# The order of the column tiles in the values products of a transformer block

### Which function is being tuned?

```
ada = c @ W_ada + b_ada;  shift1, scale1, gate1, shift2, scale2, gate2 = split(ada, 6)
h = layernorm(x) * (1 + scale1) + shift1
Q, K, V = (h @ W + b).reshape(B, N, 16, 8) for (Wq, bq), (Wk, bk), (Wv, bv)
attn = softmax(einsum('bqhd,bkhd->bhqk', Q, K) / sqrt(8))
x = x + gate1 * (einsum('bhqk,bkhd->bqhd', attn, V).reshape(B, N, 128) @ Wo + bo)
h = layernorm(x) * (1 + scale2) + shift2
return x + gate2 * (gelu(h @ W1 + b1) @ W2 + b2)
```

### What was edited?

In `values` the loops over b and g change places: b, which picks the column tile, becomes the innermost loop and g the one around it. The 32 matmuls are the same, and the signal stays on the last of them.

```diff
@@ -472,8 +472,8 @@
                 if n:
                     pe.wait_ge(attn_ready, n)
                 for j in range(2):
-                    for b in range(Q4):
-                        for g in range(HQ):
+                    for g in range(HQ):
+                        for b in range(Q4):
                             o = j * OW + g * Q4 * VW
                             last = nc.tensor.matmul(ps_o[b * N:(b + 1) * N, o:o + Q4 * VW],
                                                     probT[n % 2][:, j, g * P + b * N:g * P + (b + 1) * N],
```

### What does the profiler show before the change?

One profiled execution on the slowest core, in us unless ns is written; L12 is line 12 of the kernel. 1 busy time (PEld: TensorE's weight loads), 2 busy tenths in 40 slices (PEclk: granted clock), 3 DMA queues, 4 the chain that ended last, 5 costly groups with the idle time before them and its releaser, 6 DMA issues.

```text
span 167.4 us, 5414 instructions
## 1 busy us (share of the span) xinstructions
PE 155.6 (93%) x2135; PEld 117.4 (70%) x2135; DVE 139.6 (83%) x314; ACT 115.6 (69%) x188; POOL 100.4 (60%) x104
## 2 busy tenths in 40 slices
PE   5977879996999999999999999999999999999991
PEld 4743458675778777868767777778688778868870
DVE  4998997295799799999899999898898996939674
ACT  2888585864784783776686726986869778868960
POOL 8599992590482590570842874969725798963200
PEclk9999999999999999999999999999999999999999
DMA  4940551174554644565336230000020201202203
GB/s 129 291 131 2 118 116 36 19 107 125 92 117 92 94 103 83 80 141 88 61 73 95 35 74 4 2 4 2 0 63 4 63 25 37 63 0 67 63 24 101
DMA packets 13542, 11.82 MB, mean 71 GB/s; under 512 B 1855, under 2 KB 11342, under 8 KB 13518
## 3 DMA queue, kind: packets, MB, share of 16 engines
q1 hardware_dynamic: 12286, 10.50, 29.0%
q10 hardware_dynamic: 1232, 0.98, 2.1%
HBM read 3.35 MB, written 2.10 MB: 33 GB/s over the span
## 4 chain that ended last, share of the span: by engine, by line
PE 73%; POOL 11%; DVE 6%; issue 3%; ACT 2%; DMA 2%
PE ps_o L478 15%; PE ps_p L464 11%; PE ps_s L454 10%; PE ps_b L496 4%; PE ps_x L402 3%; POOL rstd L273 3%; PE ps_q L409 3%; PE ps_q L412 3%; PE ps_q L410 2%; POOL h_lo L321 2%; POOL xn L305 2%; PE ps_b L502 2%; POOL xn L299 2%; PE ps_k L412 2%; PE ps_b L491 2%
## 5 line engine op out<-in xcount | busy, mean ns | idle before, releaser
L765 ACT ACTIVATE probT<-ps_p 128x512 f32<-128x512 f32 x32 | 19.1, 598 | 23.5 <-PE ps_p L464 23.4
L317 POOL TENSOR_TENSOR hT<-hT,adaT 128x512 f32<-128x512 f32 x15 | 17.4, 1159 | 25.7 <-DVE hT L901 25.4
L966 DVE TENSOR_TENSOR hid_lo<-hid,hid_hi 128x512 fp32r<-128x512 f32 x32 | 25.4, 802 | 7.4 <-ACT hid L791 7.3
L478 PEld LDWEIGHTS ps_o<-vexp,probT 128*32 128x32 f32 x1024 | 23.3, 110 | 9.0 <-issue 6.5
L478 PE MATMUL ps_o<-vexp,probT 128*32 128x36 f32 x1024 | 25.2, 199 | 0.0
L321 POOL TENSOR_TENSOR h_lo<-hT,h_hi 128x512 fp32r<-128x512 f32 x14 | 18.2, 1302 | 10.7 <-ACT h_hi L779 10.7
L917 DVE TENSOR_REDUCE smax<-ps_s 128x32 f32<-128x1024 f32 x16 | 19.6, 1222 | 4.3 <-PE ps_s L454 4.2
L454 PE MATMUL ps_s<-kexp,qT 64*32 64x256 f32 x512 | 18.1, 382 | 3.6 <-issue 2.0
L464 PE MATMUL ps_p<-ident,prob 128*128 128x128 f32 x128 | 20.3, 281 | 1.1 <-ACT probT L765 1.0
L464 PEld LDWEIGHTS ps_p<-ident,prob 128*128 128x128 f32 x128 | 14.0, 140 | 9.6 <-issue 8.0
L924 DVE TENSOR_TENSOR sdif<-ps_s,smax 128x1024 f32<-128x1024 f32 x16 | 19.6, 1222 | 0.5
(11 more groups left out here) (169 smaller groups left out, 362.9 us busy)
## 6 DMA issues: line engine op xcount, KB each, us to landing
kexp<-kTm SPq DMA_DIRECT2D x53, 64.0 KB, 2.4
vexp<-vx SPq DMA_DIRECT2D x32, 72.0 KB, 2.4
x_sb<-in_x_dram SPq DMA_DIRECT2D x7, 256.0 KB, 4.2
out_dram<-x_sb SPq DMA_DIRECT2D x7, 256.0 KB, 2.3
w_sb<-in_L_cond_W_dram SPq DMA_DIRECT2D x2, 256.0 KB, 3.3
x_sb<-in_x_dram SPq DMA_DIRECT2D x2, 128.0 KB, 2.9
wada_sb<-in_L_cond_W_ada_dram ACTq DMA_DIRECT2D x1, 256.0 KB, 4.3
kexp<-kTm ACTq DMA_DIRECT2D x3, 64.0 KB, 2.6
```

Of the source, the lines that this page charges most:

```text
L317: pool.tensor_tensor(h, h, ada(SHIFT2 if u >= NS else SHIFT1, u % NS), ALU.add).then_inc(h_ready, 1)
L478: last = nc.tensor.matmul(ps_o[b * N:(b + 1) * N, o:o + Q4 * VW], probT[n % 2][:, j, g * P + b * N:g * P + (b + 1) * N], vexp[p][:, :, ((n ...
L765: nc.scalar.activation(probT[n % 2][:, j, :], ps_p[:, :], ACT.Copy).then_inc(probT_ready, 1)
L966: nc.vector.tensor_tensor(hid_lo[:, c, :], hid[:, c, :], hid_hi[:, c, :], ALU.subtract).then_inc(hid_lo_ready, 1)
```

### How long did it take before?

| | us |
|---|---|
| median of 3 runs | 170.46 |
| lowest, highest | 170.15, 172.23 |
| the profiled execution's own time | 169.36 |
| its span (first to last instruction) | 167.4 |
| PE busy | 155.6 (93%) |
| PEld busy | 117.4 (70%) |
| DVE busy | 139.6 (83%) |
| ACT busy | 115.6 (69%) |
| POOL busy | 100.4 (60%) |

### What was predicted before the run?

PE was taken to bound the kernel up to 66.69 us, then DVE with 5.5% of room. Terms 0.85 + 2.2 + 2.2 + 1.0 = 6.25 us off 169.36 gave 163.2, times 1.0065 164.2 us, range 162.0 to 167.4.

### What happened to the run time?

New time over old: 0.9637, so faster.

| | before | after |
|---|---|---|
| median, us | 170.35 (4 runs) | 164.69 (4 runs) |
| lowest, highest | 170.15, 172.23 | 163.84, 165.08 |
| ratio of the times | | 0.9637, 95% interval 0.956 to 0.9715 |
| span of the profiled execution | 167.4 | 162.7 |

The kernel became 3.6% faster: 164.69 us for a forecast of 164.2, inside the range of 162.0 to 167.4. The two spans differ by 4.7 us, the medians by 5.66.

A forecast was written before the change was run, and what follows sets the result against it.

The forecast's parts named there:

- Step 1: One values product: four column tiles abreast take 0.65 us in place of 1.50, a gain of 0.85 us per product.
- step 3: Two periods, 43.65 to 66.69 us: first product of each pays 0.24, second 0.85; 2.2 us gained (1.7 to 2.2).
- step 2: Start-up, 24.8 to 43.65 us: values(0) moves the key chain, values(1) and values(2) run in its shadow; 0.85 us gained.
- step 4: Three periods, 64.31 to 98.42 us: DVE's idle time and L893's wait give 2.2 us gained (1.0 to 3.0).
- step 5: End of attention, 98.42 to 114 us: values(14) pays about 0.4, values(15) 0.6; 1.0 us gained (0.3 to 1.5).
- Rival A: Products already run at a fixed, order-independent rate of starts, so nothing is gained: 170.5 us; chance 0.11.
- rival D: Each change of tile exposes the new tile's start, adding 10.7 us on PE: 181 us; chance 0.05.
- B: Only two column tiles of 128 rows run abreast, 1.14 us a product: 166.5 us; chance 0.08.
- the 25 ns: The Trainium skill's floor from start to start of any matmul: 1.6 us a values product, so no gain.
- Rival E: DVE or the eight key DMAs hold the second half, step 4 and step 5 give nothing: 167.4 us; chance 0.05.
- C: PE is all that counts and the full 13.6 us come through: 156.8 us; chance 0.03.

The follow-up runs named there:

- run 5: Changed kernel, but column tiles 0 and 1 alternate over all g, then tiles 2 and 3; 165.24 us, ratio 0.9717.
- run 8: Kernel before, with 16 DVE statistics instructions of the second layernorm cut from 128 to 8 columns; 170.39 us, ratio 1.0011.
- run 9: Changed kernel, with the old order in values(1) and values(2) alone; 163.31 us, ratio 0.9556.
- run 2: Changed kernel, with the old order kept in the first three products; 164.06 us, ratio 0.9612.
- run 1: The changed kernel once more, unaltered; 165.64 us, ratio 0.9683.
- run 3: The new order only in the first three products, the old order elsewhere; 171.10 us, ratio 1.0025.
- run 6: Changed kernel, but each column tile gets four records per visit in place of two; 165.12 us, ratio 0.9694.
- run 7: Changed kernel, with 16 DVE statistics instructions of the second layernorm cut from 128 to 8 columns; 164.69 us, ratio 0.9673.
- run 10: The changed kernel once more, unaltered, in the rounds of run 9; 164.61 us, ratio 0.9579.
- run 11: Changed kernel without L893 and its twin L1000, so epsilon is left out of both layernorms; 163.83 us, ratio 0.9622.
- run 12: Changed kernel without L893 and its twin L1000, and with the 16 DVE statistics instructions cut to 8 columns; 165.09 us, ratio 0.9715.
- run 4: Changed kernel, with eleven idle PE matmuls in the wait before the scores of tile 2; 164.86 us, ratio 0.9663.
- the seven: The traces of run 1, run 2, run 4, run 7, run 9, run 11 and run 12; V(7) to V(13) takes 31.03 to 31.10 us.

### Why the prediction came out, step by step

The total came out at a ratio of 0.9637 for 0.963. Step 1 was near in size (0.65 for 0.71) and right in reason, and so was step 3; step 2 missed in size and sign; step 4 had its size for a reason that fell; step 5 was too small and left out the product that paid.

**Step 1, one product.** Forecast 0.65 us, measured 0.71. Rival A (a fixed rate of starts) and rival D (each change of tile costs) are out; B (two tiles abreast) would have given 1.14, and with two tiles even run 5 gave 0.90. The rule of the Trainium skill, TensorE: Matmul & The Clock Gate, "Part 3: Packing small matmuls — row/col tiling", by which a weight load overlaps matmuls in flight only when the row group differs, does not hold for this kernel: 1024 loads of 109 ns on equal rows were busy for 10.8 us in all, side by side with matmuls busy for 12.6. An average of 0.71 us / 64 = 11 ns from record to record is also under the 25 ns that the prediction weighed beside rival A.

**Step 2, the start-up.** Forecast a gain of 0.85, measured a loss of 1.36. The chain that I had found is right: from V(0) to the key product it was 28.14 - 24.82 = 3.32 us before and 28.25 - 25.74 = 2.51 after, a gain of 0.81, and from there to the scores another 0.24 (11.73 and 11.49). Two things were missing. V(0) itself came 0.92 later. This has nothing to do with the order, since run 8 with the old order has 24.71, run 9 with the new order in V(0) 24.84, and run 2 with the old order in V(0) 25.61; the profiled execution of before was an early one, and this is part of why the spans differ by less than the medians. And I forecast that the wait would grow to 3 us but gave that no price, though in the profiled execution behind it the clock fell to 1.2 GHz and 3.78 us of work took 5.27: 1.49 us. The sum is -0.92 + 0.81 + 0.24 - 1.49 = -1.36. Of nine traces with a wait of 2.59 us or more (the changed kernel, runs 1, 3, 5, 6, 7, 10, 11 and 12) six have the fall and three (3, 11 and 12) don't; of those with a wait of at most 1.8 us (before, 2, 4, 8, 9) none has it. The Trainium skill says on the same page, "Part 1: The HAM clock gate (the "warmup" mystery)", that the hardware's look at PE's activity runs free of the kernel, so that the outcome varies from run to run; the twelve executions of run 3 agree.

**Step 3, two periods.** Forecast 2.2, measured 2.06. ACT took the transposed probabilities 3.25 us behind V(5), as I had read from before (3.27); ACT in order of time after:

```profile
58.66 0.58 ACT L765 ACTIVATE probT<-ps_p 128x512 f32<-128x512 f32 x1
```

The period from 55.41 is 10.58 us long, for which I had said 10.4. The reason held: of two shorter products one is paid and the other mostly not. With the measured product the prediction's own sum is 2 x (0.79 + 0.24) = 2.06; the miss of 0.14 is the 0.85 taken for 0.79.

**Step 4, three periods.** Forecast 2.2, measured 2.40, yet the step failed in its reason. I had taken DVE for the bound and priced its idle time and L893's wait. DVE in order of time after shows that L893 did shrink from 0.96, here in two of the periods:

```profile
72.03 0.24 DVE L893 TENSOR_SCALAR var<-mv 128x4 f32<-128x4 f32 x1
...
82.60 0.24 DVE L893 TENSOR_SCALAR var<-mv 128x4 f32<-128x4 f32 x1
```

But runs 7 and 12 cut DVE's work and runs 11 and 12 removed L893, and none moved the three periods. By the waits it is a loop through PE, DVE, POOL and ACT that holds them, and 30.44 busy of 31.50 did not make DVE the bound. That its idle time gave nearly the right number is luck. The three periods, from V(7) to V(9), V(11) and V(13), are far from equal:

| | V(7) to V(9) | V(9) to V(11) | V(11) to V(13) |
|---|---|---|---|
| before | 11.52 | 11.53 | 10.84 |
| run 1 | 10.14 | 10.58 | 10.34 |
| run 2 | 10.14 | 10.13 | 10.78 |

Before, PE's own work fills the first two (it has no gap); two shorter products would leave 11.52 - 1.6 = 9.9 us of it, but the loop stops the gain at 10.14. An undisturbed period thus gains 1.4 of the 1.6 us, and the last one, which waits for L372, as little as 0.06. In the trace of the changed kernel the first is 10.58 long: the scores at 72.79 wait 0.29 us in it, which they do in none of the seven.

**Step 5, the end.** Forecast 1.0, measured 1.6. PE in order of time, V(14) and V(15), before:

```profile
106.67 1.57 PE L478 MATMUL ps_o<-vexp,probT 128*32 128x36 f32 x64
...
112.47 1.57 PE L478 MATMUL ps_o<-vexp,probT 128*32 128x36 f32 x64
```

and after:

```profile
102.76 0.77 PE L478 MATMUL ps_o<-vexp,probT 128*32 128x36 f32 x64
...
106.17 0.63 PE L464 MATMUL ps_p<-ident,prob 128*128 128x128 f32 x4 [0.85 <-ACT probT L765]
...
108.56 0.77 PE L478 MATMUL ps_o<-vexp,probT 128*32 128x36 f32 x64
```

V(14) to V(15) is 5.80 us in both: the shorter values(14) goes whole into a wait of 0.85 us for ACT, which is as full as I had read, so its term of 0.4 was 0. What paid is values(13), for which the prediction has no term: V(13) to V(14) fell from 6.09 to 5.27 us, all of its 0.8. And values(15) paid 0.8 in place of 0.6 (from V(15) to the end 54.9 before, 54.1 after). Rival E (nothing after V(7)) is out, and so is C (all of PE's gain comes through): 10.0 us of PE time became 4.7 of the span.

Against the sum of 6.25 us the span gained 4.7: step 2 missed by 2.21 and step 3 by 0.14, and steps 4 and 5 gave back 0.8. Set against the profiled execution of before the forecast was 163.2, and the profiled one of after took 164.66, 1.5 more. Scaled to the median it was 164.2 for 164.69, since the quick execution of before that I scaled from lay 1 us under its median and that of after lies on its own. So the total is nearer than its parts, and that is luck.

### What carries over to other kernels?

Let neighbouring small matmuls write different column tiles: for products with 32 columns of weights and 36 moving, this alone halved PE's time, and two tiles in turn already give most of it. A shorter stage pays in full as long as its own engine binds, here down from 11.5 us a period, and below that only as often as it lies in the loop that binds next, here once a period of 10.14 us (runs 5 and 6). So find that loop by following the waits around one period before an engine's busy share is called the bound. Where a shorter stage only lengthens an idle wait of PE, price the clock behind that wait: here leaving two products at their old length was at least as fast.

### What was not expected of the hardware?

- The same 32 matmuls take 1.50, 0.90, 0.80 or 0.71 us by their order alone. Why is a reading: one column tile starts a record each 32 ns (161 / 5), and the next tile begins while some records of the last are still to start. It was fitted to 1.50 and 0.90 and gives 0.65 for 0.71.
- Behind waits of PE of about 3 us its clock fell to 1.2 GHz in six of nine traces, for a stretch that then took 5.1 to 5.3 us in place of 3.78; behind waits of up to 1.8 us it fell in none of five.
- A DVE instruction on 128x4 takes 0.17 us alone and up to 0.96 beside a POOL operation of 1.04, and ends with it (72.89 and 72.87 in run 7).
- Idle matmuls in a wait kept the clock in run 4, but what they win can be lost again in the next scores (0.66 us in run 4).
